# Loading the result rows of a routed expert layer back before the spare groups are through

**Profile.** One profiled execution on the slowest core, in us unless ns is written; L12 is line 12 of the kernel. 1 busy time (PEld: TensorE's weight loads), 2 busy tenths in 40 slices (PEclk: granted clock), 3 DMA queues, 4 the chain that ended last, 5 costly groups with the idle time before them and its releaser, 6 DMA issues.

```text
span 530.4 us, 11151 instructions
## 1 busy us (share of the span) xinstructions
PE 466.1 (88%) x3558; PEld 370.3 (70%) x3559; DVE 336.0 (63%) x852; ACT 224.1 (42%) x384; POOL 230.9 (44%) x420
## 2 busy tenths in 40 slices
PE   2757999999999999997999979999999999999700
PEld 2434555565565655666888869999999999999700
DVE  5478869778988895676676644444445544444347
ACT  3213565666667566754254423333333333333100
POOL 8505305464577477764764002334434433443400
PEclk9966999999999999999999999999999999999955
DMA  4835311333042302219921056777777677777076
GB/s 105 242 138 203 121 65 64 122 86 121 29 164 88 113 24 89 95 41 344 211 58 56 0 200 264 273 260 267 282 287 263 253 283 266 262 269 282 31 251 233
DMA packets 56907, 90.23 MB, mean 170 GB/s; under 512 B 8667, under 2 KB 34322, under 8 KB 56722
## 3 DMA queue, kind: packets, MB, share of 16 engines
q1 hardware_dynamic: 46022, 70.02, 37.6%
q0 software_dynamic: 4736, 10.05, 6.2%
q10 hardware_dynamic: 6112, 9.71, 5.5%
HBM read 21.72 MB, written 13.08 MB: 66 GB/s over the span
## 4 chain that ended last, share of the span: by engine, by line
PE 45%; DVE 6%; issue 1%; DMA 1%; ACTq 1%; POOL 1%; ACT 0%; POOLq 0%; DVEq 0%; SPq 0%
PE ps_b L1913 12%; PE ps_mx L1885 10%; PE ps_s L1885 10%; PE ps_s L1822 5%; PE ps_mx L1798 3%; PE ps_o L1798 2%; PE ps_o L1877 2%; DVE y_in L1285 1%; DVE x L1274 1%; DMA y_in<-results 1%; DVE y_in L1282 1%; DVE hid_s L1104 1%; ACTq L1486 1%; POOL results L704 1%; DMA results<-x_all 0%
## 5 line engine op out<-in xcount | busy, mean ns | idle before, releaser
L704 POOL DMA_INDIRECT results<-x_all x76 | 73.5, 967 | 145.3 <-DVE x_all L1249 133.2
L1510 ACT ACTIVATE act_g<-ps_mx 128x512 f32<-128x512 f32 x76 | 45.4, 598 | 111.8 <-PE ps_mx L1885 110.9
L1243 DVE TENSOR_TENSOR hid<-act_g,ps_s 128x512 f32<-128x512 f32 x76 | 52.3, 688 | 62.2 <-PE ps_s L1885 44.4
L773 DVE TENSOR_REDUCE mx<-ps_mx 128x4 f32<-128x1024 f32 x60 | 73.1, 1218 | 15.2 <-PE ps_mx L1602 15.2
L1334 ACT ACTIVATE probs<-ps_s 128x1024 f32<-128x1024 f32 x64 | 65.4, 1022 | 38.1 <-PE ps_s L1633 37.6
L1913 PE MATMUL ps_b<-w_down,hid 128*128 x608 | 74.2, 275 | 0.9 <-DVE x_all L1249 0.9
L650 POOL DMA_INDIRECT rows_sorted<-x_all,pos x64 | 63.4, 991 | 24.6 <-issue 16.6
L1885 PE MATMUL ps_mx<-rowsT,h2T 128*128 128x256 f32 x456 | 70.3, 289 | 2.1 <-DVE rowsT L1236 2.1
L1913 PEld LDWEIGHTS ps_b<-w_down,hid 128*128 128x128 f32 x608 | 70.9, 192 | 1.1 <-issue 1.1
L1652 PE MATMUL ps_o<-probs,V 128*32 128x256 f32 x512 | 68.8, 388 | 0.0
L1885 PE MATMUL ps_s<-rowsT,h2T 128*128 128x256 f32 x456 | 67.1, 282 | 0.0
(11 more groups left out here) (273 smaller groups left out, 715.0 us busy)
## 6 DMA issues: line engine op xcount, KB each, us to landing
h2T<-w_gate SPq DMA_DIRECT2D x38, 512.0 KB
h2T<-w_up SPq DMA_DIRECT2D x38, 512.0 KB
x_all<-rows_sorted SPq DMA_DIRECT2D x38, 130.0 KB, 2.2
QS<-split_q_hi SPq DMA_DIRECT2D x14, 256.0 KB
KS<-split_k_hi SPq DMA_DIRECT2D x14, 256.0 KB
x<-in_L_attn_x_dram SPq DMA_DIRECT2D x1, 2048.0 KB, 7.9
h2T<-h2c SPq DMA_DIRECT2D x8, 256.0 KB, 2.6
y_in<-results SPq DMA_DIRECT2D x4, 512.0 KB, 9.1
```

Of the source, the lines that this page charges most:

```text
L704: pool.indirect_dma_start(results, bass.IndirectOffsetOnAxis(ap=rows_in[k][:, m, ID_COL:ID_COL + 1].bitcast(U32), axis=0), y_rows[k][:, m, ...
L773: dve.tensor_reduce(mx[h][:, c // 2, :].rearrange("p (e g) -> p e g", e=2)[:, :, 2 * (c % 2):2 * (c % 2) + 2], bank, AX.X, ALU.max)\
L1243: dve.tensor_tensor(hid[par][:, 2 * h:2 * h + 2, :].rearrange("p c t -> p (c t)"), act_g[h][:, :], up_ps[h], ALU.mult)\
L1510: act.activation(act_g[h][:, :], gate_ps[h], ACT.Silu).then_inc(s["silu_done"], 1)
```

**Starting point.**

| | us |
|---|---|
| median of 3 runs (531.9 to 537.51) | 533.22 |
| the profiled execution | 532.1 |
| its span in the trace | 530.4 |
| TensorE busy | 466.1 (88%) |
| VectorE busy | 336.0 (63%) |

**Task.**

```python
def _L0_ffn_ref(x, router_w, w_gate, w_up, w_down, sw_gate, sw_up, sw_down):
    x_flat = x.reshape(-1, orig_shape[-1])                 # 4096 x 128
    logits = x_flat @ router_w.T                           # 7 experts
    top_vals, top_idx = jax.lax.top_k(logits, TOP_K)       # TOP_K = 2
    top_w = jax.nn.softmax(top_vals, axis=-1)
    combine = jnp.sum(jax.nn.one_hot(top_idx, NUM_ROUTED, dtype=x.dtype) * top_w[..., None], axis=1)
    routed_out = _swiglu(x_flat, w_gate, w_up, w_down)     # silu(x @ wg) * (x @ wu) @ wd
    mixed = jnp.einsum('end,ne->nd', routed_out, combine)
    shared_out = _swiglu(x_flat, sw_gate, sw_up, sw_down)
    return mixed + jnp.mean(shared_out, axis=0)
...
x = x + gb * _L0_ffn_ref(h, ...)
```

**Modification.** SyncE no longer waits for the stores of all 38 groups. VectorE computes, with the table, for each ring slot how far `y_stored[k]` has counted when the groups that hold rows are stored (32 for each such group); SyncE loads these six values into registers, waits for them, and for the arrival of all gate and up weights, and issues all eight loads; ScalarE issues none any more. The wait for all 38 groups stands at the end of SyncE's program.

```diff
--- before.py
+++ after.py
@@ -193,6 +193,9 @@
         group_leap = sb("group_leap", [1, GROUPS])
         group_expert = sb("group_expert", [1, GROUPS], I32)
         group_row = sb("group_row", [1, GROUPS], I32)
+        group_used = sb("group_used", [1, GROUPS])
+        ring_used = sb("ring_used", [1, RING])
+        ring_stored = sb("ring_stored", [1, RING], I32)
 
 
         act_g = [sb(f"act_g{k}", [P, HIDDEN]) for k in range(2)]
@@ -527,11 +530,19 @@
             for j in range(SP_TURNS * RING, GROUPS):
                 routed(j // RING, j % RING)
 
-            results_in(sp)
-            for g in range(0, PAIRS, 2):
+            for k in range(2):
+                sp.wait_ge(gate_here[k], DMA * len(range(k, GROUPS, 2)))
+                sp.wait_ge(up_here[k], DMA * len(range(k, GROUPS, 2)))
+            LEAST = TOP * TOKENS // GROUP
+            stored = [sp.value_load(ring_stored[0:1, k:k + 1], min_val=GROUP_TILES * DMA * len(range(k, LEAST, RING)),
+                                    max_val=GROUP_TILES * DMA * len(range(k, GROUPS, RING))) for k in range(RING)]
+            for k in range(RING):
+                sp.wait_ge(y_stored[k], stored[k])
+            for g in range(PAIRS):
                 load_results(sp, g)
             for g in range(0, PAIRS, 2):
                 store_rows(sp, g)
+            results_in(sp)
             sp.wait_ge(s["out_done"], DMA * PAIRS)
 
         @block.gpsimd
@@ -1209,6 +1220,14 @@
             wait_steps()
             step(dve.tensor_reduce(group_leap[:, :], leaps[:, :, :], AX.X, ALU.add))
             step(dve.tensor_scalar(group_expert[:, :], group_e[:, :], float(EXPERTS - 1), None, ALU.min))
+            step(dve.tensor_scalar(group_used[:, :], group_e[:, :], EXPERTS - 0.5, float(GROUP_TILES * DMA), ALU.is_lt, ALU.mult))
+            wait_steps()
+            turns, rest = GROUPS // RING, GROUPS % RING
+            step(dve.tensor_reduce(ring_used[:, :], group_used[:, 0:turns * RING].rearrange("p (t k) -> p k t", k=RING), AX.X, ALU.add))
+            wait_steps()
+            step(dve.tensor_tensor(ring_used[:, 0:rest], ring_used[:, 0:rest], group_used[:, turns * RING:GROUPS], ALU.add))
+            wait_steps()
+            step(dve.tensor_copy(ring_stored[:, :], ring_used[:, :]))
             wait_steps()
             dve.tensor_tensor(group_row[:, :], group_leap[:, :], group_lo[:, :, 0], ALU.add).then_inc(s["table_done"], 1)
 
@@ -1521,9 +1540,6 @@
                     rows_high(j + 1, u)
             silu(GROUPS - 1)
 
-            results_in(act)
-            for g in range(1, PAIRS, 2):
-                load_results(act, g)
             for g in range(1, PAIRS, 2):
                 store_rows(act, g)
```

**Effect.** New time over old: 0.9845, so faster.

| | before | changed |
|---|---|---|
| median, first measurement (4 runs of each) | 533.83 us | 527.69 us (527.21 to 527.84) |
| ratio | | 0.9845, interval 0.9802 to 0.9888 |
| median, second measurement (23 and 6 runs) | 535.98 us | 526.57 us (523.5 to 528.25) |
| ratio | | 0.9814, interval 0.9761 to 0.9866 |
| span of the profiled execution | 530.4 us | 526.1 us |

By the medians the change makes the kernel 6.1 us faster in the first measurement (533.83 - 527.69) and 9.4 us in the second (535.98 - 526.57). The ratios with their intervals are estimates from the fast runs, and not quotients of the medians: that quotient is 0.9885 in the first measurement, close to the upper end of its interval, and 0.9824 in the second. The first two rows of the table and the two traces came first; the second measurement was made with the experiments.

What follows compares the result with a forecast made beforehand. TensorE was taken to set the pace until the last group, then a tail follows with it idle. From 533.2 us, minus 8.5 for earlier loads, plus 0.8 for the table, gives 525.5; predicted 525.3 us, between 522.5 and 529.5.

Steps and rivals of the forecast that it cites:

- How far it could go: VectorE at the tail: it works in order, so sums can't begin before 501.9; at most 9.4 us to gain.
- Which group is the last with rows: Of 38 groups, 35 or 36 should hold rows: 36 gains 7.7 us, 35 or fewer the full 9.4 us.
- second indirect store: GpSimd's stores: with 36 groups, the last that counts is issued at 496.26 and lands at about 498.5.
- One queue for eight loads: Result loads: one queue should do for all eight, at one pair per 2.05 us; the DMA engines are free.
- way to the other side: If all 38 groups hold rows: no gain, table costs 0.8 us, one queue starts sums about 1 us later; 535 us.
- The table: VectorE's four more small steps, about 0.2 us each; TensorE waits for VectorE shortly after, so up to 0.8 us.
- The sum: Whole kernel: 533.2 - 8.5 + 0.8 = 525.5 us; chance of faster by over 1% 0.87.

Runs made afterwards that it cites:

- the table alone: Kernel before plus three new tiles and the four table steps, read by nobody, with loads and waits as before; 534.77 us, ratio 0.9968.

**Why the prediction came out right, and which of its steps missed.**

**The main cause.** The gain is VectorE's wait for the result rows, 9.47 us between its last weighing (scaling the last group's rows by their router weights) and its first sum, which is gone. The stretch from the last weighing to the end of the span is called the tail here. With the loads placed for 35 groups by constants and no table at all, the kernel took 525.97 us; with the same loads held back until 37 groups were stored, it took 532.28 us, and a wait of 5.75 us stood again in front of the first sum. From the last weighing to the end it is 28.57 us before, 24.8 us with the loads held for 37 groups, and 19.0 us in the changed kernel. In the changed kernel the indirect stores that count, their landing (2.23 us for the last store before) and the first load are off the path, since they run while TensorE computes spare groups. The times go with the tails: against the kernel before, the changed kernel took 9.4 us less with a tail 9.5 us shorter, the one that waits for 37 groups 3.7 us less with a tail 3.7 us shorter.

**How far it could go.** The forecast said that VectorE works in order and can't begin its sums before its last weighing is over, so 9.4 us is the most. That held: the tail became 9.5 us shorter. The loads were issued 7.6 us ahead of the first sum (499.35 to 506.97), and the first landed 3.9 us after its issue, about 3.7 us before that sum, which still began only as the last weighing ended. So a still earlier load should bring nothing; no run had one.

**Which group is the last with rows.** The forecast took the middle between 35 groups (9.4 us) and 36 (7.7 us), and so 8.5 us. This term was mis-sized by about 1 us: 35 groups hold rows. The loads, which wait for the count that the table gives, went out at 499.35, before the 36th group's stores were even issued (500.25) and 2.66 us after the 35th's second store was (496.69); with the number 35 written into the kernel they went out at the same place, 2.39 us after it. The full 9.4 us came. The forecast had a group's second indirect store land about 2.2 us after its issue, and that held (2.23 us before; 2.39 us from its issue to the loads where constants place them). The Trainium skill, DMA: Bandwidth & Descriptors, section "Anatomy of one DMA — SWDGE (gpsimd) path", gives a fixed cost of about 2.0 us plus the bytes at 436 GB/s; by that an estimate for these 64 KB is 2.15 us. The trace before agrees, with 2.23; for the spare groups' stores beside the loads it does not hold, as they took 5.8 to 6.9 us in the changed kernel.

**One queue for eight loads.** The forecast expected it to keep up with VectorE, and it did: from 500 to 510 us the DMA engines moved 264 and 357 GB/s, and no sum waited. It kept up even where the loads were held back until 37 groups were stored: the only wait there is the 5.75 us before the first sum. The forecast's way to the other side also had one queue start the sums about 1 us later than two; that step missed. On one queue the first load landed 3.8 to 4.2 us after its issue, and before, with two loads issued at once on two queues, 5.13 us after it. The Trainium skill, in the same page's section "Issuing engines are not separate DMA queues", says that transfers from different issuing engines share the same 16 DMA engines; this agrees with 329 GB/s from 508 to 511 us in the kernel before, where two queues did the loads, against 357 GB/s from 505 to 510 us in the changed kernel with one.

**The table.** The forecast took up to 0.8 us for four small steps, since TensorE waits for VectorE soon after. This step is not borne out by the times, and not refuted by the traces. The stretch from the counts to the end of the table grew from 3.15 us (250.75 to 253.90) to 3.87 us (256.51 to 260.38, with the table alone). From the counts to the last weighing it took 250.47, 250.36 and 250.38 us in the three kernels without the steps (the kernel before, and the two that place the loads by constants), 251.16 and 251.18 us in two traces with them (the table alone, and the changed kernel the second time), and 250.17 us in the first trace of the changed kernel. So two of three traces show the 0.8 us, and the third shows none. By the times, the kernel with the table alone took 534.77 us against 535.98 us, and the interval of the ratio, 0.9935 to 1.0001, leaves no room for 0.8 us more; the kernel without the table, its loads placed by constants, took 0.6 us less than the changed kernel, which is inside the spread of their runs. What the table costs stays open, between nothing and 0.8 us.

**The sum.** 8.5 - 0.8 = 7.7 us were forecast from the median of 533.2, that is 525.5 us (the 525.3 us forecast in the end is 0.2 us less, without a reason given); 527.69 us was measured first and 526.57 us then. That the time came within 1.1 us of this sum in the second measurement is in part luck. The kernel before took 535.98 us there, 2.8 us more than the 533.2 us that the sum starts from, and the gain was 1.7 us more than the 7.7 us forecast; the two errors partly cancel. The gain was 6.1 us in one comparison and 9.4 us in the other, and both intervals hold values from 7.2 to 10.6 us (0.9866 of 535.98, and 0.9802 of 533.83), among them the 9.5 us of the tail. The forecast left out how much the front (all that comes ahead of the tail) moves from one execution to the next. The kernel before alone went from 532.22 us at a mean granted clock of 0.964 to 539.73 us at 0.947 in 23 runs. Its trace, with a span of 530.4 us, came from a favourable execution: the mean granted clock was 0.961, which only one of the 23 runs exceeded, and it had the full clock from 50 to 55 us. All five traces of the other kernels ran at 0.50 there and reached the ranking step 3.4 to 4.3 us later, also the two kernels in which the table's steps are left out. That the front is late by what the clock grants, and not by any change to the code, is argued and not shown, since only one execution of the kernel before was traced. But the change's own share is small by the times: the kernel with the table alone has a late front in its trace and a median no longer than that of the kernel before. So the 5.2 us by which the changed kernel's last weighing came late in the first pair of traces are no cost of the change that the runs can show.

**What to carry to other kernels.**

A fixed count of padded work items is a place to hide a tail in: once the last item with real data is stored, what comes after can be loaded while the padding still computes, and the gain ends where the consuming engine, which takes its work in order, gets free. To size such a move, take the wait in front of the consumer (here 9.47 us) as the most, and find out first which item is the last real one, as each spare item is worth some lead (here the stores of one group followed those of the group before by 4.6 to 4.8 us, and the very last by 2.9 us). Compare traces of two kernels by the stretch that the change touches, and not by their spans: here the spans differed by 4.3 us and the stretch by 9.5 us.

**What the hardware showed that I had not expected.**

- The time of one and the same kernel moved together with TensorE's mean granted clock: 523.5 us at 0.969, 528.25 us at 0.955. In the traces the granted clock differs in the first 60 us and around 250 us, where TensorE has pauses. From 50 to 55 us it was 1.00 in the kernel before and 0.50 in the changed one, whose instructions up to there are the same. The Trainium skill, TensorE: Matmul & The Clock Gate, section "What's actually happening", says that how much runs at the lower clock varies from run to run of one kernel; the mean granted clock of the changed kernel's six executions, from 0.955 to 0.969, agrees.
- The 36th to 38th groups' indirect stores, all of spare groups, got slower while the loads ran: those issued from 500 to 503 us in the changed kernel took 6.9 us to land (median of two), the last two 5.8 us, where the last four took 2.2 us before, and one issue took 1.41 us instead of 0.97. They write to the dump area and are waited for only at the very end, so it cost nothing.
- To issue eight loads of 512 KB back to back took SyncE 8.49 us, one of them 2.57 us; four on each of two engines had taken 2.27 and 2.50 us. It was off the path too: the first sum came 7.6 us after the first issue, the sums take one pair per 2.05 us, and none waited.
